# First sums, node stage and second route of a two-layer graph network, put into one sequence of steps

**Trace summary.** How to read it: one execution, slowest core, us unless ns; L and a number is a source line. 1 busy time by engine, 2 the same in 40 slices (tenths; PEclk the granted TensorE clock), 3 DMA queues, 4 the chain that set the end, 5 groups by cost and what they waited for, 6 DMA issues and landing times.

```text
span 1808.5 us, 35568 instructions
## 1 busy us (share of the span) xinstructions
PE 1271.7 (70%) x12903; PEld 879.8 (49%) x12904; DVE 1202.1 (66%) x1487; ACT 681.4 (38%) x1308; POOL 1075.8 (59%) x1064
## 2 busy tenths in 40 slices
PE   5378877888777737888887755555553777777786
PEld 4122222322223326878876444444443666666654
DVE  9998889899999646777745211111113899898845
ACT  0556666776677701111123322222221222222221
POOL 4467878888888810000011177777775888898932
PEclk9586778887889768999975555555556889898875
DMA  8355556666666586666610476666655555655501
GB/s 269 87 155 175 176 175 195 189 196 195 202 195 204 190 283 202 214 209 204 196 41 23 118 223 207 212 215 211 209 193 181 200 199 183 207 195 193 188 1 38
DMA packets 229850, 323.05 MB, mean 179 GB/s; under 512 B 103434, under 2 KB 185488, under 8 KB 229670
## 3 DMA queue, kind: packets, MB, share of 16 engines
q1 hardware_dynamic: 200438, 234.61, 42.8%
q0 software_dynamic: 29232, 86.09, 13.1%
HBM read 185.07 MB, written 135.52 MB: 177 GB/s over the span
## 4 chain that ended last, share of the span: by engine, by line
PE 34%; DVE 19%; POOL 17%; issue 15%; DMA 7%; ACT 4%; SPq 2%; DVEq 0%; ACTq 0%; POOLq 0%
PE psum L2249 9%; POOL rec L1887 9%; DVE M L1610 8%; DMA rec<-row1s,dest 6%; PE psum L2211 6%; POOL hbuf L1899 4%; PE psum L2222 3%; POOL hbuf L1908 3%; PE psum L2368 2%; PE psum L2257 2%; DVE hot L1668 2%; PE psum L2343 2%; DVE H L2451 1%; PE psum L2407 1%; PE psum L2312 1%
## 5 line engine op out<-in xcount | busy, mean ns | idle before, releaser
L1870 POOL DMA_INDIRECT rec<-rec_row,dest x261 | 348.6, 1336 | 91.9 <-ACT rec_row L2072 47.0
L2211 PE MATMUL psum<-M,abuf 128*128 128x512 bf16 x783 | 265.6, 459 | 115.3 <-DVE M L1610 110.5
L1887 POOL DMA_INDIRECT rec<-row1s,dest x261 | 261.5, 1002 | 121.8 <-issue 61.9
L2328 PE MATMUL psum<-qwin,U 128*128 128x64 bf16 x3132 | 183.8, 236 | 150.1 <-ACT row1s L2150 136.3
L2328 PEld LDWEIGHTS psum<-qwin,U 128*128 128x128 bf16 x3132 | 165.4, 126 | 169.9 <-ACT row1s L2150 116.0
L1750 DVE TENSOR_SCALAR U<-dst,part 32x2048 bf16<-32x2048 bf16 x66 | 51.0, 773 | 284.4 <-DMA dst<-routed 284.4
L1610 DVE TENSOR_TENSOR M<-slot_no,place 128x3072 bf16<-128x3072 f16 x131 | 234.6, 1791 | 2.0
L2249 PE MATMUL psum<-rbuf,hot 128*128 128x192 bf16 x1960 | 183.1, 255 | 68.9 <-DVE hot L1668 41.3
L2066 ACT ACTIVATE U<-psum 128x512 bf16<-128x512 f32 x261 | 156.4, 599 | 163.5 <-PE psum L2211 163.3
L2072 ACT ACTIVATE rec_row<-psum 128x776 bf16<-128x776 f32 x261 | 212.5, 816 | 13.5 <-PE psum L2222 12.8
L1882 POOL TENSOR_TENSOR rstd<-var,power 128x7 f32<-128x7 f32 x7 | 13.0, 1861 | 334.3 <-DVE var L1700 334.3
(11 more groups left out here) (230 smaller groups left out, 1924.1 us busy)
## 6 DMA issues: line engine op xcount, KB each, us to landing
rbuf<-rec SPq DMA_DIRECT2D x49, 970.0 KB, 5.1
keyb<-keyT SPq DMA_DIRECT2D x49, 640.0 KB, 5.6
r1buf<-rec SPq DMA_DIRECT2D x49, 640.0 KB, 4.4
routed<-U SPq DMA_DIRECT2D x65, 396.0 KB
U<-routed SPq DMA_DIRECT2D x65, 384.0 KB
stage<-in_edge_attr SPq DMA_DIRECT2D x65, 192.0 KB, 4.3
rec<-zero_rec SPq DMA_DIRECT2D x1, 9312.0 KB, 30.5
dst_b<-routed SPq DMA_DIRECT2D x65, 128.0 KB, 2.5
```

What stands on the lines that cost most here:

```text
L1870: pool.indirect_dma_start(out=rec0, out_offset=bass.IndirectOffsetOnAxis(ap=dest[:, j:j + 1], axis=0), in_=rec[j % RB][:, :], in_offset=No ...
L1887: pool.indirect_dma_start(out=rec1, out_offset=bass.IndirectOffsetOnAxis(ap=dest[:, j:j + 1], axis=0), in_=row1[j % RB][:, :], in_offset=N ...
L2211: ins = pe.matmul(psum[:, i % 2, :], abuf[s][:, i % QG, k, :], M[i // 2 % 3][:, i % 2 * KE + k, :], start=(k == 0), stop=(k == KE - 1))
L2328: ins = pe.matmul(psum[:, 6 + j % 2, c * D:(c + 1) * D], U1[sg % 4][:, q, c * P:(c + 1) * P], qwin[sg % 4][:, q, a, :], start=(a == 0), st ...
```

**Starting point.**

| | us |
|---|---|
| time, median of 3 runs (1793.94 to 1803.55) | 1801.81 |
| the profiled execution, its own time | 1810.15 |
| its span | 1808.5 |
| busy: PE 1271.7, DVE 1202.1, POOL 1075.8, ACT 681.4 | |

**Computes.**

```python
# layer 0: attention sums over the edges that leave a node
head, tail, rel = x[src], x[dst], relation_emb[edge_type]
att = sigmoid(concat([head, rel]) @ att_w + att_b)
agg = segment_sum(att * tail, src, 6250)
x = layernorm(x + tanh(agg @ W_w.T + W_b))
# layer 1: an edge network, summed over the edges that leave a node
h = relu(concat([x[src], x[dst], edge_attr]) @ ew1 + eb1)
aggregated = segment_sum(h @ ew2 + eb2, src, 6250)
y = relu(concat([x, aggregated]) @ nw1 + nb1) @ nw2 + nb2
out = layernorm(x + y)
```

**Patch.** The three stages become one loop of 63 steps on every engine. Step s has bucket s (while there is one); the node work of chunk k is cut into phases that stand in steps 7k + 7 to 7k + 13; and the loads of routes are given out over the steps from 14 on, so that a load that needs chunks up to c comes behind the store of chunk c (`chunk_of`). That a load's nodes lie in the chunks up to its own is tested on the data in the prelude, by one more flag (`d_ahead`). `keyp` and `q_out` become rings, the tiles of the three stages lie beside each other, and PSUM is dealt out anew: banks 0 and 1 for the sums (both halves of a bucket in one bank), 2 and 3 for the route, 4 to 7 for the nodes. On TensorE the order of a bucket's matmuls changes: all of one half, then all of the other. The broadcast rows of node numbers are loaded straight into `U` and `U1` and compared in place, in both routes, so the tiles `dst_b` and `dst1` go.

The diff, cut to its core:

```diff
+NODES_CHUNK = C7 * P
+PER_GROUP = N * GR / E
+AHEAD_NODES = 96
+LEAD = 14
+SG_BOUND = [0] + [int((NODES_CHUNK * (c + 1) - AHEAD_NODES) / PER_GROUP) // QG for c in range(NC - 1)] + [NSG]
+STEPS = C7 * (NC - 1) + LEAD + C7
+KEYS_STEP = HI + C7 - 1
+assert KEYS_STEP + NC < STEPS
+SG_AT = [[] for _ in range(STEPS + 1)]
+for c in range(NC):
+    for sg in range(SG_BOUND[c], SG_BOUND[c + 1]):
+        SG_AT[C7 * c + LEAD + (sg - SG_BOUND[c]) * C7 // (SG_BOUND[c + 1] - SG_BOUND[c])].append(sg)
+GROUPS_AT = [[j for sg in sgs for j in range(sg * QG, min(sg * QG + QG, NG))] for sgs in SG_AT]
+def chunk_of(sg):
+    return max(c for c in range(NC) if SG_BOUND[c] <= sg)
+def in_stage(s, phase):
+    k, r = divmod(s - C7 - phase, C7)
+    return k if r == 0 and 0 <= k < NC else None
...
-        keyp = sb("keyp", [P, TILES, 2 * S, 2], bf16, sums)
+        keyp = [sb(f"keyp{s}", [P, TB, 2 * S, 2], bf16, sums) for s in range(3)]
+        keypr = [sb(f"keypr{s}", [P, 1, 2 * S, 2], bf16, sums) for s in range(2)]
...
+        U1 = [sb(f"U1_{s}", [P, QG, SC], bf16, sums) for s in range(4)]
+        qwin = [sb(f"qwin{s}", [P, QG, 3, D], bf16, sums) for s in range(4)]
+        row1 = [sb(f"row1s_{s}", [P, S * D], to=sums) for s in range(RB)]
...
+            def hot_pairs(b):
+                dve.wait_ge(keyp_ready, b + 1 + (b + QG) // QG - (1 if b == HI - 1 else 0))
+                if b >= 2:
+                    dve.wait_ge(v_done, b - 1)
+                one_hot(hot0[b % 2][:, :, :], keyp[b % 3][:, :, :, :].rearrange("p t y two -> p (t y) two"), TB * 2 * S).then_inc(hot0_ready, 1)
+                add_keys(b * TB, TB, keyp[b % 3][:, :, :, :]).then_inc(keyc_ready, 1)
...
-            for b in range(HI):
-                dve.wait_ge(keyp_ready, b + 1 + (b + QG) // QG - (1 if b == HI - 1 else 0))
-                if b >= 2:
-                    dve.wait_ge(v_done, b - 1)
-                one_hot(hot0[b % 2][:, :, :], keyp[:, b * TB:b * TB + TB, :, :].rearrange("p t y two -> p (t y) two"), TB * 2 * S).then_inc(hot0_ready, 1)
-                add_keys(b * TB, TB).then_inc(keyc_ready, 1)
-                if b % QG == 0 and b < HI - 1:
-                    k = b // QG
-                    if k >= 2:
-                        dve.wait_ge(v_done, b - QG)
-                    one_hot(hot0r[k % 2][:, :, :], keyp[:, TILES_F + k, :, :], 2 * S).then_inc(hot0r_ready, 1)
-                    add_keys(TILES_F + k, 1).then_inc(keyc_ready, 1)
-                if b >= 1:
-                    sums_of(b - 1)
-            sums_of(HI - 1)
...
-            for c in range(NC + 4):
-                if c < NC:
-                    rows = th[c % 2][:, :, :]
-                    dve.wait_ge(n_th, c + 1)
-                    nstep(dve.tensor_tensor(rows, rows, xs[:, chunks[c], :], ALU.add))
-                    centre(nstep, rows, x1[:, chunks[c], 0:D], c % 2)
-                    at["var", c] = k[0]
-                if 1 <= c <= NC:
-                    dve.wait_ge(n_rstd, c)
-                    scale(x1[:, chunks[c - 1], 0:D], (c - 1) % 2).then_inc(n_x1, 1)
-                if c >= 4:
-                    last_of(c - 4)
-                if 0 <= c - 2 < NC:
-                    rest_of(c - 2)
...
+            def node_one_hot(sg):
                 dve.wait_ge(dst1_in[sg % 2], 16 * (sg // 2 + 1))
-                if sg >= 4:
-                    dve.wait_ge(t1_done, 4 * sg - 12)
                 real = min(QG, NG - sg * QG)
-                dve.tensor_scalar(U1[sg % 4][3 * A:P, 0:real, :], dst1[sg % 2][3 * A:P, 0:real, :], part_32[3 * A:P, 0:1], None, ALU.is_equal).then_inc(b1_ready, 1)
+                dve.tensor_scalar(U1[sg % 4][3 * A:P, 0:real, :], U1[sg % 4][3 * A:P, 0:real, :], part_32[3 * A:P, 0:1], None, ALU.is_equal).then_inc(b1_ready, 1)
+            for s in range(STEPS):
+                if s + 1 < HI:
+                    hot_pairs(s + 1)
+                if 0 <= s - 1 < HI:
+                    sums_of(s - 1)
+                for sg in SG_AT[s + 1]:
+                    node_one_hot(sg)
+                for phase, work in ((1, normalize), (2, scale_rows), (4, rest_of), (5, last_of)):
+                    if in_stage(s, phase) is not None:
+                        work(in_stage(s, phase))
...
+            pool.wait_ge(zeroed1, 32)
+            def power_of(k):
...
-            pool.wait_ge(zeroed1, 32)
-            for j in range(NG):
-                pool.wait_ge(row1_ready, j + 1)
-                pool.indirect_dma_start(out=rec1, out_offset=bass.IndirectOffsetOnAxis(ap=dest[:, j:j + 1], axis=0),
-                                        in_=row1[j % RB][:, :], in_offset=None).then_inc(scattered[j % RB], 16)
+            for s in range(STEPS):
+                for i, j in enumerate(GROUPS_AT[s]):
+                    pool.wait_ge(row1_ready, j + 1)
+                    pool.indirect_dma_start(out=rec1, out_offset=bass.IndirectOffsetOnAxis(ap=dest[:, j:j + 1], axis=0),
+                                            in_=row1[j % RB][:, :], in_offset=None).then_inc(scattered[j % RB], 16)
+                    if i == 1 and in_stage(s, 2) is not None:
+                        power_of(in_stage(s, 2))
...
+            def load_routes(sg):
                 real = min(QG, NG - sg * QG)
                 if sg >= 4:
                     sp.wait_ge(t1_done, 4 * sg - 12)
-                sp.dma_start(U1[sg % 4][0:3 * A, 0:real, :], routed[sg, 0:3 * A, 0:real, :]).then_inc(routes_in[sg % 4], 16)
                 if sg >= 2:
                     sp.wait_ge(b1_ready, sg - 1)
-                sp.dma_start(dst1[sg % 2][3 * A:P, 0:real, :], routed[sg, AR - 1:AR, 0:real, :].to_broadcast([NW, real, SC])).then_inc(dst1_in[sg % 2], 16)
+                sp.dma_start(U1[sg % 4][3 * A:P, 0:real, :], routed[sg, AR - 1:AR, 0:real, :].to_broadcast([NW, real, SC])).then_inc(dst1_in[sg % 2], 16)
+                sp.dma_start(U1[sg % 4][0:3 * A, 0:real, :], routed[sg, 0:3 * A, 0:real, :]).then_inc(routes_in[sg % 4], 16)
+                sp.wait_ge(q_stored, 16 * (chunk_of(sg) + 1))
                 load_q_windows(sg)
+            def store_q(k):
+                sp.wait_ge(n_split, 2 * k + 2)
+                sp.dma_start(q_parts[k * C7 * P:(k + 1) * C7 * P].rearrange("(h p) a d -> p h a d", p=P), q_out[k % 2][:, :, :, :]).then_inc(q_stored, 16)
+            load_bucket(0)
+            sp.wait_ge(xs_zero, 1)
+            sp.dma_start(xs[:, 0:HI - 1, :], x[0:last, :].rearrange("(h p) d -> p h d", p=P)).then_inc(xs_in, 16)
+            sp.dma_start(xs[0:N - last, HI - 1, :], x[last:N, :]).then_inc(xs_in, 16)
+            load_bucket(1)
+            sp.wait_ge(qwin_set, 4)
+            for s in range(STEPS):
+                if s + 2 < HI:
+                    load_bucket(s + 2)
+                if s == 2:
+                    zero_tails(rec1, zero_rec[:, :].bitcast(f32), S * D, zeroed1)
+                if in_stage(s, 6) is not None:
+                    store_q(in_stage(s, 6))
+                if s == KEYS_STEP + 1:
+                    sp.wait_ge(k_copied, 2)
+                    sp.dma_start(keyT[0:8 * P, :].rearrange("(n p) c -> p n c", p=P), key_rows[:, 0:8, :]).then_inc(k_stored, 16)
+                    sp.dma_start(keyT[8 * P:TILES * S, :], key_rows[0:TILES * S - 8 * P, 8, :]).then_inc(k_stored, 16)
+                for sg in SG_AT[s + 1]:
+                    load_routes(sg)
...
+                    act.activation(weighed[b % 2][:, r, :], psum[:, b % 2, r * 3 * D:(r + 1) * 3 * D], ACT.Copy,
                                    scale=att[:, r, b:b + 1]).then_inc(weighed_ready, 1)
...
+            for s in range(STEPS):
+                if 0 <= s - 1 < HI:
+                    weigh(s - 1)
+                for i, j in enumerate(GROUPS_AT[s]):
+                    if i == 2:
+                        node_work(s)
+                    act.wait_ge(t1_done, j + 1)
+                    if j >= RB:
+                        act.wait_ge(scattered[j % RB], n_scattered[j % RB] + 16 * (j // RB))
+                    act.activation(row1[j % RB][:, :], psum[:, 2 + j % 2, 0:S * D], ACT.Copy).then_inc(row1_ready, 1)
+                if len(GROUPS_AT[s]) <= 2:
+                    node_work(s)
+                if s + 2 < HI:
+                    pair_bucket(s + 2)
...
+            def node_work(s):
+                for phase, work in ((0, transpose_agg), (1, linear_of), (3, transpose_x1), (4, p_and_q)):
+                    if in_stage(s, phase) is not None:
+                        work(in_stage(s, phase))
...
+            pe.wait_ge(late_set, 2)
+            for s in range(STEPS):
+                groups, parts = GROUPS_AT[s], 2 * (TB + 1)
+                for i in range(parts):
+                    if s < HI and i % (TB + 1) < TB:
+                        sum_tile(s, i // (TB + 1), i % (TB + 1))
+                    elif s < HI - 1:
+                        sum_remainder(s, i // (TB + 1))
+                    for j in groups[i * len(groups) // parts:(i + 1) * len(groups) // parts]:
```

(202 more changed lines are left out.)

198 lines of the change are left out of this document (64 added, 134 removed).

**Estimate beforehand.** TensorE's work was taken to bound the overlapped middle steps, with handoffs and crowded DMA queues added. From 690 us, 65 + 370 + 107 = 542 us replaced 685, about 140 us less: 1665 us, range 1600 to 1735.

**After the run.**

| | before | changed |
|---|---|---|
| median, 10 runs each (lowest to highest), us | 1797.0 (1784.8 to 1813.9) | 1626.9 (1613.7 to 1655.2) |
| span of the profiled execution, us | 1808.5 | 1618.2 |

A forecast was written before the change was run, and what follows sets the result against it.

The forecast's parts named there:

- The tail: Last 14 steps, second-route groups alone: 81 groups at 1.32 us each, 107 us.
- The head: First 14 steps, buckets alone before the second route's groups start: 14 x 4.65 = 65 us.
- The middle: 35 steps running a bucket, node work and 180 of 261 groups together: 370 us with handoffs and crowded DMA queues.
- TensorE's work: Middle steps: bucket about 4.3 us, 5.1 groups at 0.68 us, node work 1.3 us; 35 steps about 320 us.
- handoffs and crowded queues: Middle steps: handoffs and crowded DMA queues raise about 320 us of TensorE work to 370 us.
- GpSimd's 6.8 us a step: Middle steps: GpSimd's 6.8 us a step was said to fit beneath TensorE's work.
- The feared side: Middle steps: rbuf loads and scatters collide, 16 us a step, about 1850 us; chance of slower by over 0.5%: 0.08.

**Why the prediction was right.**

**The cause.** The kernel got 170 us faster because most of the second route, in which TensorE was busy 0.53 and VectorE 0.14 of the time and GpSimd, idle in the first sums, 0.76, now runs in steps that the first sums need anyway. With buckets and nodes in common steps but the route behind them, the kernel took 1767.6 us (two runs): about 141 of the 170 us come from the route's overlap, some 28 from the rest. The traces agree. The last number before the semicolon is the start of the last scatter, of the first and of the second route, before and then after:

```profile
L1870 POOL DMA_INDIRECT rec<-rec_row,dest x261: 957/1287/2547, 105.7 to 638.2; - x131
L1887 POOL DMA_INDIRECT rec<-row1s,dest x261: 956/963/1482, 1031.5 to 1371.2; - x131
L1897 POOL DMA_INDIRECT rec<-rec_row,dest x261: 957/1289/2537, 107.7 to 618.9; - x131
L1916 POOL DMA_INDIRECT rec<-row1s,dest x261: 956/963/3435, 747.6 to 1180.6; - x131
```

Between the two it was 733 us before and 562 after, 171 less, and 704 with the route put back behind; what follows took 437 us before and after.

**Term by term.** The prediction split that stretch into 14 steps of buckets alone (65 us, behind a start that was left as it was), 35 mixed steps in which a bucket, node work and some five groups run together (370 us) and 14 steps of groups alone (107 us). From 638.2 us, where the last scatter of before started, its terms make 52 + 65 + 370 + 107 = 594 us; 562 were measured.

- The tail was right: 111 us, the scatters again at GpSimd's pace.
- The head was some 12 us too short (117 forecast, 129 measured). One part is a reading: 228 us were divided by all 49 buckets, but only some 45 of them run in that stretch, which makes 5.0 us a bucket and not 4.65, or 5 us over 14 steps.
- The middle was sized too long: 322 us, or 9.2 a step, where 10.6 were allowed. TensorE's work had been priced at 9.1 us a step (about 320 us) by the rows of before, of which the route's and the nodes' come from stages with a granted clock of 0.56, and handoffs were put on top. In the mixed steps the granted clock is 0.93 of full speed, a group takes 0.55 us (12 matmuls at 100.4 us for 2196) where 0.68 were taken, and TensorE is busy 265.7 / 35 = 7.6 us a step. That is the step that failed, on the good side: work that moves into a busy stage must be priced at that stage's clock. TensorE's idle time, 323 - 266 = 57 us, is close to the 50 us allowed for handoffs and crowded queues. That the measured 322 us equal the 320 of bare TensorE work is chance.

**What was missed.** GpSimd's 6.8 us a step were said to fit beneath. They are more, and only just fit: a scatter that starts while VectorE runs its 2.8 us one-hot ends 0.83 us after it, the mean goes from 1002 to 1392 ns, and GpSimd is taken (247.8 + 42.1) / 35 = 8.3 of 9.2 us a step by scatters. That this did no harm to the forecast is luck. The page of before had a hint: the first route's scatters, which run beside VectorE's one-hots, took 1336 ns on average. It had no effect on the outcome that a test could show by itself, because a second limit stands at nearly the same height: TensorE waited 41 us for windows of Q, in part behind the store of Q (18.8 us). With the one-hots left out (old ones used) the time stayed at 1627.8 us; without the windows' loads it stayed at 1627.4; without both it fell to 1583.4. Leaving out two thirds of the route's matmuls moved nothing, with or without the one-hots (1633.9 and 1623.1 us). That freed only 27 and 21 us of TensorE's busy time while its waits for windows stayed, but it shows that TensorE's own work did not set the pace alone, as the prediction's sum had it.

The Trainium skill, page "SBUF — State Buffer", section "Who interferes with whom", says that a VectorE instruction with two SBUF inputs contends with a GpSimd instruction that reads SBUF. The trace agrees: the bf16 one-hot and an f32 maximum of the same 2.82 us, both with two inputs, held the scatters alike (means of 1392 and 1419 ns, 1001 to 1030 without either), while 12 of the 14 scatters that began under one of VectorE's one-input reductions (0.6 to 0.8 us) kept their 0.96 or 0.97 us, the other two running on into a compare.

**The feared side.** The prediction's way to a slower kernel was bucket loads and scatters that collide, to 16 us a mixed step and 1850 us in all. It did not come. The DMA share rose from 0.6 to 0.85 and the rate to 266 GB/s, while ScalarE's wait for scatters to land went down, 203.8 us for the whole route before and 65.7 us after, 38.4 of them in the mixed steps.

**What to carry to other kernels.**

Before merging two stages, price each engine's work at the clock of the stage it moves into, and look for engines that will meet for the first time: an indirect DMA on GpSimd cost up to 3.4 us in place of 0.96 beside a long two-input operation of VectorE. When a merged stage has several engines busy for about 0.8 of the time, taking one cost away may show nothing at all; take two away together before calling either harmless. Small loads that gate a fast engine may deserve a place ahead of the bulk ones and of waits for a store; no run here tried it.

**What the runs showed of the hardware.**

- The hold is not a matter of bf16: an f32 operation of the same 2.82 us held scatters too, to the same 0.83 us after its end (844.82 + 3.01 against 844.18 + 2.82).
- With two thirds of the route's matmuls left out, TensorE's granted clock in the mixed steps fell from 0.93 to 0.87 (0.85 without the one-hots). With some 1,460 matmuls fewer the route's busy time fell by 44 us, not by the 67 that go by their share: four matmuls of a group took 0.31 us where twelve took 0.55. The rest of TensorE's work took 17 us more at the lower clock, so only 27 us came free (21 without the one-hots).
- The DMA engines reached a share of 0.92 and 292 GB/s over 290 us without the windows and one-hots; 0.85 and 266 GB/s in the changed kernel was not their ceiling.
- The first route, nearly alike in all kernels here, started its last scatter anywhere from 613.8 us (mean granted clock 0.85 until then) to 653.8 us (0.78) in the profiled executions. The 19 us by which it came earlier in the changed kernel's profile than in the one before are no larger than that spread and are not counted as gain.
